# Sorting the experts by rows on VectorE instead of GpSimd, loading the second place's rows first, and another order of VectorE's closing branch

## The chip, the cores and the metric

One core of a Trainium2 chip runs the kernel. The time is device microseconds (us) of one execution, taken as the median of 3 runs. The views and rows below come from one further execution that the hardware profiler recorded. Names as in the profile: PE is TensorE (PEld its weight loads), DVE is VectorE, ACT is ScalarE, POOL is GpSimd, SP is SyncE, which issues most DMAs; a name with q behind it (SPq, DVEq) is the engine's own sequencer.

## The reference

All tensors are float32. 8 sequences of 112 rows and 512 columns go through an attention block (layer norm, keys and values from 375 context rows and the 112 new ones, softmax, output product, residual) and then a mixture of 8 experts with 2 chosen per row:

```python
def _L0_ffn_ref(hidden_states, gate_weight, gate_up_proj, down_proj):
    ...
    router_logits = x @ gate_weight.T
    probs = jax.nn.softmax(router_logits.astype(jnp.float32), axis=-1)
    top_v, top_i = jax.lax.top_k(probs, top_k)
    ...
    def expert_step(acc, inp):
        gu, dp, w = inp
        gate, up = jnp.split(x @ gu.T, 2, axis=-1)
        hidden = jax.nn.silu(gate) * up
        y = hidden @ dp.T
        return (acc + w[:, None] * y, None)
```

Each expert has 2 x 1024 x 512 weights for gate and up and 512 x 1024 for down.

## The kernel before, in words

There is no scheduler: each engine has its own program, written out in the order in which it runs, and the programs meet at semaphores.

**Attention and routing.** The 8 sequences go by in 4 pairs. Matrix products are done in three passes on a high and a low part of each float32 operand. For each pair VectorE picks the two best experts of each row (`topk`) and works out the places of these rows in a DRAM table `slots` (`rows`), which has a stretch for each expert. GpSimd then scatters the normalised rows there with indirect DMAs (`scatter`, L1552), four for each pair but the first.

**Experts.** Each expert is cut into 8 units; a unit is 128 x 1536 weights (`ng`, 768 KB), loaded by SyncE, split by ScalarE (`hi_u` writes `uh`, L787) and VectorE (`lo_u` writes `ul`, L1065) and used by TensorE (`pe_gu` for gate and up, L510 and L512, and `pe_down`, L619 to L621). ScalarE and VectorE work three units ahead of TensorE (`LG = 3`) and four `ng` buffers exist. An expert's rows are loaded into `xe` (514 KB) and transposed on TensorE at units 4 and 6 of the expert ahead of it (`pe_eT`, L308). The first expert is always expert 0; its rows are built on chip ahead of the last scatter (`early`, `pick`), so that its products can begin before `slots` is complete. All other experts stand in an order by their number of rows, most first, and the later places take fewer rows each (`CAPS` 256, 256, 256, 256, 224, 224, 224, 192).

**The order.** TensorE adds up the rows of each expert (`total`), VectorE copies the counts out of PSUM (`count`, `filled`, semaphore `counted`), and GpSimd sorts in `places()`: key = 8 x count + tie, a table of which key is above which, ranks, a table of places, and from it `order`, an expert's number for each place (semaphore `order_ok`). This takes 18 small instructions behind its last scatter, nearly all of them waiting for the one ahead, and three that fill a table of the `CAPS`. GpSimd goes on in the same function to `mosti` (`most_ok`), which says whether an expert has more rows than its place takes. SyncE loads the rows of expert 0 (`load_xe(0, 0)`; only their weights and row numbers are used), waits for `order_ok`, reads the second place's expert into a register and loads its rows, then enters a loop that reads four places and loads the units of those experts, unit 7 of expert 0 among them:

```python
for a in range(2):
    sp.wait_ge(scattered[a], sent(a, PAIRS))
sp.wait_ge(early_T, 2)
load_xe(0, 0)
sp.wait_ge(order_ok, 1)
...
load_xe(sp.snap(placed(1) * ER), 1)
```

**The ending.** Were an expert to have too many rows, a large loop for the rest would run; every engine has it behind a branch on `mosti`. VectorE decides ahead of the last two units (14 and 15 of the last pair of experts); `finish()` is what it does for these and for the last output rows.

Of the kernel before, what the change touches and what calls it, by code (L numbers as in the profile page):

```python
# [4 lines left out]
F32 = mybir.dt.float32  # L5
# [38 lines left out]
def build_kernel(nc, x, ctxT, ctxn, w_all, gwt, units, out):  # L44
# [3 lines left out]
    with stack:  # L48
        def sem(name):
            return stack.enter_context(nc.semaphore(name))  # L50
# [15 lines left out]
        def sb(name, shape, dt):  # L66
            offset = top[0]
            top[0] += size(shape, dt)
            return at(name, shape, dt, offset)
# [15 lines left out]
        aspare = sb("aspare", [1, 1], F32)  # L85
        flags = sb("flags", [1, 64], F32)
# [48 lines left out]
        tie = table("tie", [1, NE], F32)  # L135
# [349 lines left out]
        counted, sort_step, order_ok = sem("counted"), sem("sort_step"), sem("order_ok")  # L485
        UB = 2 * IT
# [574 lines left out]
        def _(dve):  # L1061
# [341 lines left out]

            def looped(first, last, f):
                before = chain[0] + chain[1]
                per = LINKS[f.__name__]
                with dve.Fori(first, last) as p:
                    chain[0], chain[1] = before + (p - first) * per, 0
                    f(p, True)
                    assert chain[1] == per, (f.__name__, chain[1])  # L1410
                chain[0], chain[1] = before + (last - first) * per, 0
# [6 lines left out]
            dve.wait_ge(counted, 1)  # L1418
# [18 lines left out]
            links = list(chain)  # L1437
            with dve.If(longest > CAP):
# [11 lines left out]
            chain[0], chain[1] = links  # L1450
            short[0] = 0
            finish()

        @block.gpsimd
        def _(pool):
# [99 lines left out]
            def body(p, more):  # L1555
# [3 lines left out]
                if p == 0:  # L1559
# [3 lines left out]
                    lo_v(1, 1)  # L1563
                else:
# [35 lines left out]
            def places():  # L1600

                g_.memset(tie[:, 0:1], 65536.0).then_inc(sort_step, 1)
                g_.tensor_scalar(tie[:, 1:NE], iota8[0:1, 1:NE], -1.0, None, ALU.mult).then_inc(sort_step, 1)
                done[0] += 2
                for first in range(NE):
                    if first == 0 or CAPS[first] != CAPS[first - 1]:
# [4 lines left out]
                step(g_.tensor_scalar(key[:, :], count[:, :], 8.0, None, ALU.mult))  # L1611
                step(g_.tensor_tensor(key[:, :], key[:, :], tie[:, :], ALU.add))
                step(g_.tensor_tensor(above[:, :, :], key[:, :].unsqueeze(1).to_broadcast([1, NE, NE]),
                                      key[:, :].unsqueeze(2).to_broadcast([1, NE, NE]), ALU.subtract))
                step(g_.tensor_scalar(above[:, :, :], above[:, :, :], 0.0, 1.0, ALU.max, ALU.min))
                total_of(rank, above)
                step(g_.tensor_tensor(at_place[:, :, :], rank[:, :].unsqueeze(1).to_broadcast([1, NE, NE]),
                                      iota8[0:1, :].unsqueeze(2).to_broadcast([1, NE, NE]), ALU.subtract))
                step(g_.tensor_tensor(at_place[:, :, :], at_place[:, :, :], at_place[:, :, :], ALU.mult))
                step(g_.tensor_scalar(at_place[:, :, :], at_place[:, :, :], 1.0, -1.0, ALU.min, ALU.mult))  # L1620
                step(g_.tensor_scalar(at_place[:, :, :], at_place[:, :, :], 1.0, None, ALU.add))
                step(g_.tensor_tensor(named[:, :, :], at_place[:, :, :],
                                      iota8[0:1, :].unsqueeze(1).to_broadcast([1, NE, NE]), ALU.mult))
                total_of(orderf, named)
                g_.tensor_copy(order[:, :], orderf[:, :]).then_inc(order_ok, 1)
# [61 lines left out]
        def _(sp):  # L1687
# [102 lines left out]
            sp.wait_ge(early_T, 2)  # L1790
            load_xe(0, 0)
# [6 lines left out]
            load_xe(sp.snap(placed(1) * ER), 1)  # L1798

# [96 lines left out]
```

## Time and profile before

| | |
|---|---|
| median of 3 runs | 442.25 us (441.88 to 442.41) |
| the profiled execution | 442.55 us, of which its span 440.5 us |
| busy in the span | PE 426.7 us (97%), DVE 341.6 (78%), ACT 252.0 (57%), POOL 114.3 (26%) |
| mean granted TensorE clock | 0.993 of full speed |
| DMA | 90.41 MB, 205 GB/s in the mean |

The span runs from the first to the last instruction. The busy shares are means over the whole span; a busy PE is not a PE at its peak, since matmuls are pipelined and their ends are modelled.

### The profile page before, as it was taken

The page shows a single profiled execution, that of the slowest core. Times are in us where ns is not written, and L with a number is a line of the kernel's source. Part 1 is how long each engine was busy: PE and PEld are TensorE (multiplying, and loading weights), DVE is VectorE, ACT ScalarE, POOL GpSimd, SP SyncE. Part 2 cuts the span into 40 slices and gives each one's busy share as a digit, 9 for nine tenths or more (in the row PEclk, how much of TensorE's full clock was granted, in tenths as well). Part 3 has the DMA queues.
Part 4 walks back from the last instruction along what each step waited for, and adds up shares of the span by engine and source line. Part 5 has one row for each costly group of instructions (what it writes and reads, how often), then busy time and mean ns, then how long its engine had stood idle before and what let it go on. Part 6 is the DMA issues. An engine that isn't in the chain of part 4 may idle for free.

```text
span 440.5 us, 6782 instructions
## 1 busy us (share of the span) xinstructions
PE 426.7 (97%) x2456; PEld 365.2 (83%) x2456; DVE 341.6 (78%) x657; ACT 252.0 (57%) x428; POOL 114.3 (26%) x164
## 2 busy tenths in 40 slices
PE   8999999999998999799999999999999999999993
PEld 6978988888886788588888888888888888888881
DVE  5865656755757778769889898889999999998862
ACT  4566536634554566457656656665766666657630
POOL 7062071272418448700200300300300300300331
PEclk9999999999999999999999999999999999999998
DMA  8998997324595285485956974875885875966511
GB/s 267 353 314 248 260 178 228 153 78 148 192 141 226 99 286 168 118 341 211 268 186 199 229 241 150 237 249 177 195 297 184 246 267 178 270 216 200 133 37 39
DMA packets 27624, 90.41 MB, mean 205 GB/s; under 512 B 2656, under 2 KB 8800, under 8 KB 27584
## 3 DMA queue, kind: packets, MB, share of 16 engines
q1 hardware_dynamic: 24288, 81.96, 58.6%
q0 software_dynamic: 3296, 7.95, 8.5%
q8 instruction: 21, 0.34, 0.3%
q14 instruction: 19, 0.16, 0.1%
HBM read 75.78 MB, written 14.12 MB: 204 GB/s over the span
## 4 chain that ended last, share of the span: by engine, by line
PE 83%; DVE 6%; POOL 4%; ACT 3%; issue 2%; DMA 1%; POOLq 0%; SPq 0%; DVEq 0%
PE T L510 11%; PE PJ L510 10%; PE T L512 5%; PE PJ L512 5%; PE T L308 3%; PE PJ L295 3%; PE SC L619 3%; PE PJ L297 3%; PE PJ L296 3%; PE SC L620 3%; PE SC L621 3%; DVE ul L1065 2%; PE SC L341 2%; ACT uh L787 2%; PE SC L325 2%
## 5 line engine op out<-in xcount | busy, mean ns | idle before, releaser
L1065 DVE TENSOR_TENSOR ul<-ng,uh 128x1536 fp32r<-128x1536 f32 (+1 forms) x64 | 111.4, 1741 | 10.3 <-ACT uh L787 7.6
L787 ACT ACTIVATE uh<-ng 128x1536 fp32r<-128x1536 f32 x64 | 94.6, 1478 | 5.6 <-DMA ng<-in_units 5.6
L510 PE MATMUL T<-eb,uh 128*128 128x512 f32 (+2 forms) x248 | 83.6, 384 | 0.0
L510 PE MATMUL PJ<-eb,uh 128*128 128x512 f32 (+2 forms) x248 | 83.1, 383 | 0.0
L512 PE MATMUL T<-eb,ul 128*128 128x256 f32 (+2 forms) x248 | 67.2, 271 | 0.0
L512 PE MATMUL PJ<-eb,ul 128*128 128x256 f32 (+2 forms) x248 | 67.1, 270 | 0.0
L1647 POOL DMA_INDIRECT out<-ys,yidx x14 | 24.5, 1750 | 157.9 <-ACT ys L987 155.8
L510 PEld LDWEIGHTS T<-eb,uh 128*128 128x128 f32 x248 | 46.6, 188 | 8.2
L510 PEld LDWEIGHTS PJ<-eb,uh 128*128 128x128 f32 x248 | 46.6, 188 | 8.1 <-issue 0.3
L512 PEld LDWEIGHTS T<-eb,ul 128*128 128x128 f32 x248 | 47.0, 189 | 1.3
L512 PEld LDWEIGHTS PJ<-eb,ul 128*128 128x128 f32 x248 | 47.0, 190 | 1.3
L1518 POOL TENSOR_TENSOR vl<-vs,vh 128x512 fp32r<-128x512 f32 (+1 forms) x24 | 31.6, 1353 | 11.7 <-DVE xr L1173 9.7
L1005 ACT ACTIVATE hs<-gs 128x256 f32<-128x256 f32 (+2 forms) x63 | 25.0, 397 | 11.2 <-DVE gs L1368 10.8
L1389 DVE TENSOR_TENSOR hf<-us,hs 128x256 f32<-128x256 f32 (+2 forms) x63 | 25.6, 407 | 4.3 <-ACT hs L1005 2.4
L787 ACT ACTIVATE us<-PJ 128x256 f32<-128x256 f32 (+2 forms) x32 | 11.8, 368 | 28.8 <-PE PJ L512 28.7
L1391 DVE TENSOR_TENSOR hl<-hf,hh 128x256 fp32r<-128x256 f32 (+2 forms) x64 | 25.9, 405 | 2.2
L619 PE MATMUL SC<-uh,hh 128*128 128x512 f32 x64 | 26.6, 415 | 0.0
L620 PE MATMUL SC<-ul,hh 128*128 128x512 f32 x64 | 25.5, 398 | 0.0
L621 PE MATMUL SC<-uh,hl 128*128 128x512 f32 x64 | 25.4, 397 | 0.0
L787 ACT ACTIVATE us<-T 128x256 f32<-128x256 f32 (+2 forms) x31 | 11.5, 370 | 24.3 <-PE T L512 24.2
L787 ACT ACTIVATE gs<-PJ 128x256 f32<-128x256 f32 (+2 forms) x32 | 11.7, 366 | 18.1 <-PE PJ L512 17.4
L1552 POOL DMA_INDIRECT slots<-xr,idx x14 | 16.7, 1196 | 18.7 <-issue 17.1
(278 smaller groups left out, 938.9 us busy)
## 6 DMA issues: line engine op xcount, KB each, us to landing
ng<-in_units SPq DMA_DIRECT2D x64, 768.0 KB, 4.6
vs<-in_ctxn SPq DMA_DIRECT2D x8, 768.0 KB, 4.8
kTs<-in_ctxT SPq DMA_DIRECT2D x8, 750.0 KB, 9.9
slots<-zero SPq DMA_DIRECT2D x8, 514.0 KB, 13.9
xe<-slots SPq DMA_DIRECT2D x8, 514.0 KB, 3.7
wTs<-in_weights SPq DMA_DIRECT2D x8, 512.0 KB, 7.8
xt<-in_x SPq DMA_DIRECT2D x7, 256.0 KB, 14.8
out<-xt SPq DMA_DIRECT2D x7, 256.0 KB, 4.7
```

Source lines behind the costliest of these rows:

```text
L510: nc.tensor.matmul(o[:, 0:2 * c].rearrange("p (h s) -> p h s", h=2), wh, both[:, k, :, 0:c], start=k == 0, stop=False)
L512: return nc.tensor.matmul(o[:, 0:c], wl, both[:, k, 0, 0:c], start=False, stop=k == KT - 1)
L619: nc.tensor.matmul(o, hh[b][:, s], wh, start=i == 0, stop=False)
L620: nc.tensor.matmul(o, hh[b][:, s], wl, start=False, stop=False)
L621: last = nc.tensor.matmul(o, hl[b][:, s], wh, start=False, stop=i == IT - 1)
L787: nc.scalar.activation(o, i, ACT.Copy).then_inc(s, 1)
L1005: nc.scalar.activation(hs[b][:, 0:n], gs[b][:, 0:n], ACT.Silu).then_inc(silu_ok, 1)
L1065: v.tensor_tensor(o, whole, hi.bitcast(F32), ALU.subtract).then_inc(s, 1)
L1389: link(v.tensor_tensor(hf[b][:, 0:n], us[b][:, 0:n], hs[b][:, 0:n], ALU.mult))
L1391: v.tensor_tensor(hl[b][:, 0:n], hf[b][:, 0:n], hh[b][:, 0:n].bitcast(F32), ALU.subtract)\
L1518: g_.tensor_tensor(vl[a][0:n, j, :], vs[a][0:n, j, :], vh[a][0:n, j, :].bitcast(F32), ALU.subtract).then_inc(v_lo, 1)
L1647: pool.indirect_dma_start(out[:, :], bass.IndirectOffsetOnAxis(yidx[0:r, e, t:t + 1], 0), ys[0:r, t, :], None, compute_op=ALU.add).then_in ...
```

## The change

`tie` gets memory of its own, 32 bytes in each partition, which moves all tensors behind it by as much. GpSimd fills it in the first pair. VectorE sorts in seven instructions, `sort()`, between the last part of unit 2's low half and its first sum for unit 0, where it had waited for its own count. GpSimd's `places()` keeps what follows the order. SyncE waits for the order first, loads the second place's rows, and then those of expert 0. VectorE's `finish()` moves into a first branch of its own, taken as fall-through when no expert is too long, and the loop's branch comes behind it.

```diff
+        tie = sb("tie", [1, NE], F32)
...
-        tie = table("tie", [1, NE], F32)
...
+            def sort():
+
+                dve.wait_ge(tie_ok, 1)
+                link(v.scalar_tensor_tensor(key[:, :], T[2][0:1, 0:8], 8.0, tie[:, :], ALU.mult, ALU.add))
+                link(v.tensor_tensor(above[:, :, :], key[:, :].unsqueeze(1).to_broadcast([1, NE, NE]),
+                                     key[:, :].unsqueeze(2).to_broadcast([1, NE, NE]), ALU.is_gt))
+                link(v.reduce_sum(rank[:, :], above[:, :, :], AX.X))
+                link(v.tensor_tensor(at_place[:, :, :], rank[:, :].unsqueeze(1).to_broadcast([1, NE, NE]),
+                                     iota8[0:1, :].unsqueeze(2).to_broadcast([1, NE, NE]), ALU.is_equal))
+                link(v.tensor_tensor(named[:, :, :], at_place[:, :, :],
+                                     iota8[0:1, :].unsqueeze(1).to_broadcast([1, NE, NE]), ALU.mult))
+                link(v.reduce_sum(orderf[:, :], named[:, :, :], AX.X))
+                v.tensor_copy(order[:, :], orderf[:, :]).then_inc(order_ok, 1)
+
...
-            dve.wait_ge(counted, 1)
+            sort()
             sum_g(0, 0)
...
             links = list(chain)
+            with dve.If(longest < CAP + 1):
+                finish()
+            chain[0], chain[1] = links
+            short[0] = 0
             with dve.If(longest > CAP):
                 finish()
                 short[0] += 1
...
-            chain[0], chain[1] = links
-            short[0] = 0
-            finish()
...
                     lo_v(1, 1)
+                    g_.tensor_scalar(tie[:, :], iota8[0:1, :], -1.0, None, ALU.mult).then_inc(wtie, 1)
+                    pool.wait_ge(wtie, 1)
+                    g_.memset(tie[:, 0:1], 65536.0).then_inc(tie_ok, 1)
...
                 pool.wait_ge(counted, 1)
-                step(g_.tensor_scalar(key[:, :], count[:, :], 8.0, None, ALU.mult))
-                step(g_.tensor_tensor(key[:, :], key[:, :], tie[:, :], ALU.add))
...
-                total_of(orderf, named)
-                g_.tensor_copy(order[:, :], orderf[:, :]).then_inc(order_ok, 1)
+                pool.wait_ge(order_ok, 1)
...
+            sp.wait_ge(order_ok, 1)
...
+            load_xe(sp.snap(placed(1) * ER), 1)
             sp.wait_ge(early_T, 2)
             load_xe(0, 0)
-            sp.wait_ge(order_ok, 1)
...
-            load_xe(sp.snap(placed(1) * ER), 1)
```

VectorE before, from the counts to its first unit (the numbers behind a name tell buffers apart; `gs` to `hl` is the work on one unit of the hidden layer):

```order
231 L1415 COPY count<-T 1x8 [waits total]
232 L1416 CAST filled<-T 1x8
233 L1065 TENSOR_TENSOR ul_188<-ng_169,uh_180 128x512
234 L1368 TENSOR_TENSOR gs_196<-PJ,gs_196 128x256 [waits g_copy,counted]
235 L1387 TENSOR_TENSOR us_198<-PJ,us_198 128x256 [waits u_copy]
```

And VectorE in the changed kernel at the same place:

```order
232 L1431 CAST filled<-T 1x8
233 L1066 TENSOR_TENSOR ul_188<-ng_169,uh_180 128x512
234 L1408 SCALAR_TENSOR_TENSOR key<-T,tie 1x8 [waits tie_ok]
235 L1409 TENSOR_TENSOR above<-key 1x64 [waits vchain]
236 L1411 TENSOR_REDUCE rank<-above 1x8 [waits vchain]
237 L1412 TENSOR_TENSOR at_place<-rank,iota_53 1x64 [waits vchain]
238 L1414 TENSOR_TENSOR named<-at_place,iota_53 1x64 [waits vchain]
239 L1416 TENSOR_REDUCE orderf<-named 1x8 [waits vchain]
240 L1417 CAST order<-orderf 1x8 [waits vchain]
241 L1369 TENSOR_TENSOR gs_196<-PJ,gs_196 128x256 [waits g_copy]
```

Seven instructions stand ahead of the sum of unit 0, each of them waiting for the one ahead of it.

SyncE before, behind its last unit loads that need no order (`xe_172` is the buffer of even places, `xe_173` that of odd ones):

```order
42 L1760 DMA ng_169<-in_units 128x1536 [waits u_lo]
43 L1776 DMA xe_172<-slots 128x2x514 [waits scattered1,early_T,scattered0,x2_out]
44 L1796 TENSOR_LOAD order [waits order_ok]
45 L1796 ISA x2
46 L1776 ISA
47 L1776 DMA xe_173<-slots 128x2x514
48 L1820 UNCONDITIONAL_BRANCH
```

And SyncE in the changed kernel:

```order
42 L1762 DMA ng_169<-in_units 128x1536 [waits u_lo]
43 L1796 TENSOR_LOAD order [waits scattered1,order_ok,scattered0,x2_out]
44 L1796 ISA x2
45 L1778 ISA
46 L1778 DMA xe_173<-slots 128x2x514
47 L1778 DMA xe_172<-slots 128x2x514 [waits early_T]
48 L1822 UNCONDITIONAL_BRANCH
```

The two loads have changed places, and the wait for the scatters now stands ahead of the read of the order.

VectorE's ending in the changed kernel (before it, the branch L1438 stood directly ahead of the `finish()` that belongs to the loop for the rest, and the usual one stood behind that loop, some 300 rows on):

```order
644 L1453 COMPARE_AND_BRANCH
645 L1369 TENSOR_TENSOR gs_196<-PJ,gs_196 128x192 [waits g_copy]
...
653 L1447 SCALAR_TENSOR_TENSOR ys<-R,xe_173,so_far 128x512 [waits y_mm,far_in]
654 L1447 SCALAR_TENSOR_TENSOR ys<-T,xe_173,so_far 64x512 [waits y_mm]
655 L1453 UNCONDITIONAL_BRANCH
656 L1457 COMPARE_AND_BRANCH
```

The sum of unit 14 follows its branch at once, and two branches now stand behind the last output rows.

## Rows read from the trace of the kernel before

**Rows 1.** The page's part 4: shares of the chain that ended last
```profile
PE 83%; DVE 6%; POOL 4%; ACT 3%; issue 2%; DMA 1%; POOLq 0%; SPq 0%; DVEq 0%
```

**Rows 2.** That chain in order of time: start us, us, what
```profile
180.02 0.27 POOL order L1625
...
181.69 3.77 DMA xe<-slots
```

**Rows 3.** Timeline of TensorE: start, us, engine line op out<-in [idle before <-releaser]
```profile
169.50 0.40 PE L619 MATMUL SC<-uh,hh 128*128 128x512 f32 x1
...
185.51 1.12 PE L308 MATMUL R<-ident,xe 128*128 128x128 f32 x4 [3.22 <-DMA xe<-slots]
...
188.76 0.40 PE L510 MATMUL T<-eb,uh 128*128 128x512 f32 x1
...
195.74 0.60 PE L308 MATMUL T<-ident,xe 128*128 128x128 f32 x4
196.10 0.48 PE L619 MATMUL SC<-uh,hh 128*128 128x512 f32 x1
...
197.57 0.39 PE L510 MATMUL T<-eb,uh 128*128 128x512 f32 x1
```

**Rows 4.** Busy us by stretch: PE, PEld, DVE, ACT, POOL, then granted clock, DMA, GB/s
```profile
186.00:187.00 1.00, 1.00 (x5) 0.90 (x5) 0.00 (x0) 0.00 (x0) 0.00 (x0) 0.50 0.85 154
```

**Rows 5.** SyncE's waits: who waited for whom, us, times, longest
```profile
SPq L1789 <- DMA slots<-xr,idx: 9.9, 1, 9.9
...
SPq L1796 <- POOL order L1625: 3.9, 1, 3.9
```

**Rows 6.** Timeline of SyncE: its DMA issues
```profile
176.00 6.10 SPq L1776 DMA_DIRECT2D xe<-slots  x2
```

**Rows 7.** DMA issues one by one: KB each, us from issue to landing
```profile
early<-slots SPq DMA_DIRECT2D x1, 514.0 KB, 4.3
...
xe<-slots SPq DMA_DIRECT2D x1, 514.0 KB, 6.7
...
ng<-in_units SPq DMA_DIRECT2D x1, 768.0 KB, 4.1
```

**Rows 8.** Timeline of ScalarE: unit 7 of the first expert
```profile
189.29 1.49 ACT L787 ACTIVATE uh<-ng 128x1536 fp32r<-128x1536 f32 x1 [5.62 <-DMA ng<-in_units]
```

**Rows 9.** Timeline of VectorE, from the last routing to its first units
```profile
159.77 0.19 DVE L1193 TENSOR_TENSOR mask<-iota,ix 128x32 f32<-128x32 f32 x1
...
164.97 0.67 DVE L1065 TENSOR_TENSOR ul<-ng,uh 128x512 fp32r<-128x512 f32 x1
166.91 0.42 DVE L1368 TENSOR_TENSOR gs<-PJ,gs 128x256 f32<-128x256 f32 x1 [1.27 <-ACT gs L787]
...
168.68 0.42 DVE L1391 TENSOR_TENSOR hl<-hf,hh 128x256 fp32r<-128x256 f32 x1
...
194.65 0.42 DVE L1391 TENSOR_TENSOR hl<-hf,hh 128x256 fp32r<-128x256 f32 x1
```

**Rows 10.** Timeline of all engines in the third pair's routing, VectorE and GpSimd
```profile
132.12 7.52 POOL L1518 TENSOR_TENSOR vl<-vs,vh 128x512 fp32r<-128x512 f32 x6 [5.18 <-DVE xr L1173]
...
135.97 1.21 DVE L1197 TENSOR_TENSOR mboth<-mask 128x16 bf16<-128x16 f32 x1
```

**Rows 11.** Timeline of GpSimd: the last scatter
```profile
168.05 1.09 POOL L1552 DMA_INDIRECT slots<-xr,idx  x1 [0.30 <-issue]
```

**Rows 12.** The chain that ended last, at VectorE's closing branch
```profile
425.72 2.78 issue
```

**Rows 13.** Timeline of TensorE at the end
```profile
430.46 0.50 PE L619 MATMUL R<-uh,hh 128*128 128x512 f32 x1 [0.49 <-DVE hl L1391]
```

**Rows 14.** Sequencer instructions by line: ns min/median/max, first and last start us
```profile
L48 DVEq DRAIN  x1: 834/834/834, 433.5 to 433.5; - x1
L48 POOLq DRAIN  x1: 5928/5928/5928, 434.4 to 434.4; - x1
...
L774 PEldq COMPARE_BRANCH  x1: 3509/3509/3509, 432.3 to 432.3; - x1
```

More of the change, by code:

```diff
@@ L485, in build_kernel @@
         counted, sort_step, order_ok = sem("counted"), sem("sort_step"), sem("order_ok")
+        wtie, tie_ok = sem("wtie"), sem("tie_ok")
         UB = 2 * IT
@@ L1600, in places @@
             def places():
-                g_.memset(tie[:, 0:1], 65536.0).then_inc(sort_step, 1)
-                g_.tensor_scalar(tie[:, 1:NE], iota8[0:1, 1:NE], -1.0, None, ALU.mult).then_inc(sort_step, 1)
-                done[0] += 2
                 for first in range(NE):
@@ L1610, in places @@
                 pool.wait_ge(counted, 1)
-                step(g_.tensor_scalar(key[:, :], count[:, :], 8.0, None, ALU.mult))
-                step(g_.tensor_tensor(key[:, :], key[:, :], tie[:, :], ALU.add))
[L1613 to L1623, printed above, removed]
-                total_of(orderf, named)
-                g_.tensor_copy(order[:, :], orderf[:, :]).then_inc(order_ok, 1)
+                pool.wait_ge(order_ok, 1)
                 step(g_.tensor_tensor(capped[:, :, :], at_place[:, :, :].rearrange("o p e -> o e p"),
@@ L1789, in _ @@
                 sp.wait_ge(scattered[a], sent(a, PAIRS))
-            sp.wait_ge(early_T, 2)
-            load_xe(0, 0)
             sp.wait_ge(order_ok, 1)
@@ L1798, in _ @@
             load_xe(sp.snap(placed(1) * ER), 1)
+            sp.wait_ge(early_T, 2)
+            load_xe(0, 0)
             def experts(it, names, row2=0, row3=0, more=True):
```

## The prediction

> **What bounds the kernel now.** The page's chain of the work that ended last comes first: TensorE holds 83% of it [rows 1]. So an edit on another engine counts only where that engine lets TensorE stand still, or at the very end, where TensorE has finished. The same chain in order of time shows two such places. One is the start of the experts: the chain leaves TensorE for GpSimd's last scatters and its sort, whose last step (`order`) ends at 180.28 us, goes through SyncE to the load of the second place's rows, issued at 181.69, and comes back with their landing 3.77 us later [rows 2]. The other is VectorE's closing branch, and comes below.
>
> TensorE's own timeline shows the price of the first. It stands idle for 3.22 us until 185.51, ahead of the transposes of `xe` [rows 3]. Then it is slow: the granted clock is 0.50 in the next stretch, the 1.2 GHz level [rows 4]. The four transposes and the six products behind them take 188.76 - 185.51 = 3.25 us; the same ten matmuls at full clock, two units later, take 197.57 - 195.74 = 1.83 us [rows 3]. So the stop costs 3.22 + 1.42 = 4.64 us. Matmuls start a little ahead of the modelled end of the one before, so the true gap is nearer 3.35 than 3.22; I count 4.7. From there to the last expert the chain stays on TensorE, so what it gains there is still gained at the end.
>
> **What the sort's move is worth.** SyncE waited twice there: for the scatters until 176.00, when it issued the rows of expert 0, and then 3.9 us for the order [rows 5, 6]. The order can therefore come no earlier than the scatters let it be used: of the roughly 13 us by which the order itself moves, only about 4.3 count. From the order's end to the issue of the rows it took 181.69 - 180.28 = 1.41 us [rows 2]; this stays, as reading the register is now behind the scatters. The second place's rows are then issued at 176.00 + 1.41 = 177.41.
>
> They take 3.77 us alone [rows 2]. Now the rows of expert 0 follow some 0.4 us behind, on the same queue. Two rows bound what that does: the early rows, with 256 KB issued behind them, took 4.3, and the slowest load of expert rows, amid unit loads and a scatter-add, 6.7 [rows 7]. I take 4.3, since nothing but the follower is under way: landing at 181.7. TensorE wants them where its wait began, 185.51 - 3.22 = 182.3. The whole stop goes, with 0.6 us to spare: **4.7 us**. At 6.7 they land at 184.1, TensorE waits 1.8 and, if its clock falls as before, loses up to 1.4 more; 1.5 to 2.9 us are left.
>
> What is late next is unit 7 of expert 0, which was issued behind the loop's four register reads and landed 4.1 us after its issue [rows 7]; ScalarE had waited 5.62 us for it until 189.29 [rows 8], so it was issued at about 185.2, 3.5 behind the second place's rows. Now two loads, 0.4 each, stand ahead of the same reads: issue at 177.41 + 0.4 + 3.5 = 181.3, 3.9 earlier. ScalarE's and VectorE's chain behind it moves by those 3.9, TensorE's by 4.7. Before, the hidden layer of unit 5 was ready at 194.65 + 0.42 = 195.07 [rows 9] and TensorE came to it at 196.10 [rows 3]: 1.03 of slack, of which 0.8 is used. I deduct 0.1, and 0.6 at most if unit 7 lands as much later as the early rows did.
>
> **What the sort costs VectorE.** Its pause: unit 2's last part ends at 165.64, the first sum begins at 166.91, after 1.27 idle [rows 9]. A small dependent instruction, the 128x32 mask, takes 0.19, with 0.03 to the next [rows 9]. Seven at 0.19 to 0.25 with the gap are 1.4 to 1.7 us; taking 1.55, the sum begins about 0.25 late. The hidden layer of unit 0 then ends at 168.68 + 0.42 + 0.25 = 169.35 [rows 9], and TensorE begins the product on it at 169.50, straight behind its other work [rows 3]. Cost zero; at 1.7 us it would be 0.1. The cover is just those 0.4 us: each tenth beyond is TensorE's.
>
> A dearer price stands in the trace. In the third pair's routing a 128x16 addition took 1.21 us instead of 0.2, while GpSimd was in a run of large subtractions of 1.25 us each [rows 10]: VectorE's small instructions with two SBUF inputs were held, one after the other. In the pause GpSimd issues scatters. Beside the last of them, at 168.05 to 169.14 [rows 11], VectorE's `hl`, also with two SBUF inputs, began at 168.68 and took its usual 0.42 [rows 9]. So I take the small price; the dear one is among the rivals.
>
> GpSimd's two instructions for `tie` go into the pause behind the first pair's subtractions, long ahead of any use, and its 18 sort steps vanish; what is left for it (`mosti`) is needed only at the end. The shift by 32 bytes has no row; I take nothing for it either way.
>
> **The closing branch.** After VectorE's branch the chain shows 2.78 us in which it waits for nothing [rows 12]: the jump over the loop for the rest. A fall-through has the next instruction at hand, so VectorE comes to unit 14 some 2.8 us sooner. But most of that was hidden by TensorE's last product of unit 15: TensorE waited 0.49 us, and its first matmul behind that was slower (0.50 us, 0.40 for the same line elsewhere) [rows 3, 13]. Unit 15's own hidden layer then becomes the next limit and takes back little. I count **0.6 us**, between 0.4 and 0.8, and 0 if a branch not taken stalls as well.
>
> **Sum.** 4.7 - 0.1 - 0 + 0.6 = 5.2. The profiled execution took 442.55, so 437.35 by its own measure; the median of the runs is 0.3 lower, and so I forecast **437.1 us** as the median, 5.1 below 442.25 (1.2%). A difference of 0.2%, 0.9 us, is about the least that can be told from none.
>
> **Rivals.**
> - *The second load crowds the first* (10%). The rows of the second place share the DMA engines with those of expert 0 and land up to 6.7 us after issue: 1.5 to 2.9 gained in the middle, 0.6 at the end, so 438.7 to 440.2. For it: several loads at once did take 6.7 [rows 7]. Against: the early rows lost only some 0.6 to the one behind.
> - *The ending gives nothing* (8%). Either the branch not taken stalls like the taken one, or VectorE, which now has two branches behind its last output, ends last: it drained from 433.5, GpSimd from 434.4 for 5.93 us, to 440.3, and TensorE's own jump took 3.51 [rows 14]. Two such jumps from 433.5 end at 440.5, level with GpSimd. 437.7.
> - *GpSimd's scatters hold three steps of the sort* (4%): `above`, `at_place` and `named`, each with two SBUF inputs, wait for a scatter's issue of 1.1 us, as `mboth` waited for a subtraction [rows 10, 11]. The sum of unit 0 then begins 0.25 + 3.3 late, TensorE stops 3.1 us at 169.50 and pays up to 1.4 for its clock: a gain of 0.7 to 2.1, 440.2 to 441.6. Against: `hl` beside a scatter. The Trainium skill, "SBUF — State Buffer", section "Who interferes with whom", speaks for this one: a VectorE instruction with two SBUF inputs contends there with a GpSimd instruction that reads SBUF, and the later one waits for the whole of the other. The trace agrees for GpSimd's arithmetic (1.21 us) and not for a scatter's issue (0.42 us).
> - *Nothing is gained in the middle* (5%): the scatters land later than at 176.00, since VectorE is busier in the stretch where they are issued. It takes 3.8 us of delay to lose everything. 441.7.
> - *Slower* (3%): all seven steps are held as `mboth` was. At 1.21 each the sort takes 8.5 us, the first sum comes 7.2 late, the hidden layer of unit 0 at 176.3, and TensorE stops 6.8 us at 169.50 and pays 1.4 for its clock: 8.2, less the stop of 4.7 that it replaces and 0.6 of the ending: 2.9 slower, 445.2. It turns from gain to loss where the sort takes more than about 5.6 us, 0.8 for each instruction.
>
> The forecast itself, within about 0.9 us, has 70%. The range 435.9 to 439.5 holds it, the ending without gain and the better half of the first rival: some 83%. Faster by over 0.2% are the forecast, the first two rivals and nearly all of the third: 92%; within 0.2% lie the fourth and the rest of the third: 5%; slower: 3%.
>
> **What would show each step.** Right: the sort ends at about 167.2 and the sum of unit 0 starts there; SyncE's wait for the order is gone and that for the scatters still ends near 176; the second place's rows are issued at 177.4 and land before 182; TensorE goes from 166 to 200 without a stop and at clock 1.00; ScalarE waits about 1.7 us for unit 7 instead of 5.6; VectorE's gap of 3 us at its closing branch is gone and TensorE runs through units 14 and 15. Wrong: a wait of TensorE for `xe` or for unit 5's hidden layer in 182 to 192, one for unit 0's near 169.5, sort steps of 1 us, or a drain of VectorE that ends behind GpSimd's.

## The result and the profile after

The changed kernel takes **435.88 us** in the median of 4 runs (435.63 to 436.07), the kernel before 442.06 beside it (441.79 to 442.41): the ratio is 0.9852, its 95% interval [0.9834, 0.9869]. The gain is 6.2 us where 5.1 were forecast, and the time lies 0.02 us below the forecast's range. The profiled executions took 435.63 and 442.55 us, their spans are 433.8 and 440.5.

The shares of the chain that ended last show what went: TensorE's share grew from 83 to 86%, GpSimd's fell from 4 to 1% [rows 1].

```profile
PE 86%; DVE 5%; DMA 3%; POOL 1%; ACT 1%; issue 1%; SPq 1%; POOLq 0%; DVEq 0%
```

VectorE's timeline shows the sort in its pause. Its first step starts at 164.40 and its last ends at 165.96, 1.56 us, each of the larger steps at 0.21; unit 0's first sum follows at 165.88 (before: 166.91 [rows 9], in an execution that was 1.2 us later at this point). The two lower rows belong to unit 8's rows and to unit 14.

```profile
164.40 0.15 DVE L1408 SCALAR_TENSOR_TENSOR key<-T,tie 1x8 f32<-1x8 f32 x1
...
165.80 0.16 DVE L1417 CAST order<-orderf 1x8 int32<-1x8 f32 x1
165.88 0.41 DVE L1369 TENSOR_TENSOR gs<-PJ,gs 128x256 f32<-128x256 f32 x1
...
195.70 0.68 DVE L1066 TENSOR_TENSOR eb<-T,eb 128x512 fp32r<-128x512 f32 x1
...
420.45 0.36 DVE L1369 TENSOR_TENSOR gs<-PJ,gs 128x192 f32<-128x192 f32 x1 [0.64 <-ACT gs L788]
```

SyncE's waits, its timeline and the landing of two of its loads: the wait for the order [rows 5] is gone, that for the scatters is left. The second place's rows go out at 175.38 and land 3.8 us later; unit 7, the first of the six issues at 179.66, lands in 4.3.

```profile
SPq L1791 <- DMA slots<-xr,idx: 9.4, 1, 9.4
```
```profile
175.38 1.24 SPq L1778 DMA_DIRECT2D xe<-slots  x2
179.66 12.32 SPq L1762 DMA_DIRECT2D ng<-in_units  x6
```
```profile
xe<-slots SPq DMA_DIRECT2D x1, 514.0 KB, 3.8
...
ng<-in_units SPq DMA_DIRECT2D x1, 768.0 KB, 4.3
```

TensorE's timeline answers to [rows 3, 13]. The product on unit 0's hidden layer and the transposes at 180.95 follow without a wait. At 196.52 it waits 0.55 us for `eb`, the split rows of the second half; the profile of before has no wait there. At the end the product on unit 14 has no wait.

```profile
168.31 0.40 PE L620 MATMUL SC<-uh,hh 128*128 128x512 f32 x1
...
180.83 0.28 PE L513 MATMUL PJ<-eb,ul 128*128 128x256 f32 x1
180.95 0.60 PE L308 MATMUL R<-ident,xe 128*128 128x128 f32 x4
...
190.15 0.48 PE L620 MATMUL SC<-uh,hh 128*128 128x512 f32 x1
...
196.52 0.47 PE L511 MATMUL PJ<-eb,uh 128*128 128x512 f32 x1 [0.55 <-DVE eb L1066]
...
424.55 0.41 PE L620 MATMUL R<-uh,hh 128*128 128x512 f32 x1
```

The clock behind the place of the old stop is 1.00 (2.4 GHz), where it was 0.50 [rows 4], and ScalarE's wait for unit 7 has shrunk from 5.62 [rows 8] to 1.46 us:

```profile
181.00:182.00 1.00, 1.00 (x8) 0.91 (x7) 1.00 (x2) 0.38 (x1) 0.00 (x0) 1.00 0.69 264
...
186.00:187.00 1.00, 1.00 (x6) 0.79 (x6) 1.00 (x1) 0.55 (x3) 0.00 (x0) 1.00 1.00 414
```
```profile
184.03 1.49 ACT L788 ACTIVATE uh<-ng 128x1536 fp32r<-128x1536 f32 x1 [1.46 <-DMA ng<-in_units]
```

The sequencer's rows at the closing branches (ns; start in us): the branch ahead of unit 14 takes 55 ns, and unit 14's sum starts at once. The second branch, which is now the one that jumps, is issued at 427.6, and VectorE's drain follows at 430.6, well before GpSimd's ends at 433.6.

```profile
L1453 DVEq COMPARE_BRANCH  x1: 55/55/55, 420.4 to 420.4; - x1
L1457 DVEq COMPARE_BRANCH  x1: 67/67/67, 427.6 to 427.6; - x1
...
L48 POOLq DRAIN  x1: 5154/5154/5154, 428.4 to 428.4; - x1
...
L48 DVEq DRAIN  x1: 63/63/63, 430.6 to 430.6; - x1
```

**Where the 6.9 us between the two profiled executions lie.** Subtract the starts of like products of TensorE. The experts begin 1.18 us earlier (160.23 against 161.41). From the last row product ahead of the second place's rows (180.83; 182.02 before) to the first product of the next unit's output (190.15; 196.10) it takes 9.32 instead of 14.08 us: 4.76 gained. From there to unit 8's first row product (196.52; 201.78 before) 0.69 are lost again, at the closing branch 0.72 gained, and the last scatter's drain on GpSimd is shorter by 0.77 (5.15 against 5.93 us [rows 14]). That is 6.74; the rest lies around the span.

Two of these pieces have no edit in them. Ahead of the experts, VectorE waits for the third pair's scatter; GpSimd's run of subtractions begins when that wait is over, and holds VectorE's small two-input instructions that fall beside it. First before, then after: the wait was 2.68 and 1.72 us, and `mnew` was held in the one and not in the other.

```profile
131.49 0.55 DVE L1173 TENSOR_SCALAR xr<-xt,mv,rs 128x512 f32<-128x512 f32 x1 [2.68 <-DMA slots<-xr,idx]
...
138.34 1.32 DVE L1204 TENSOR_TENSOR mnew<-mboth 128x8 bf16<-128x8 bf16 x1
```
```profile
130.22 0.55 DVE L1174 TENSOR_SCALAR xr<-xt,mv,rs 128x512 f32<-128x512 f32 x1 [1.72 <-DMA slots<-xr,idx]
...
138.28 0.15 DVE L1205 TENSOR_TENSOR mnew<-mboth 128x8 bf16<-128x8 bf16 x1
```

### The profile page after: what moved, and what is told of

The parts are those of the page before. It is cut to its first block, busy times and chain, and to the rows that moved or that the text cites. A ratio compares the mean times of both kernels' runs of the same rounds, so it can differ in the third digit from the quotient of the medians.

```text
span 433.8 us, 6773 instructions
## 1 busy us (share of the span) xinstructions
PE 424.5 (98%) x2456; PEld 363.5 (84%) x2456; DVE 341.7 (79%) x664; ACT 251.9 (58%) x428; POOL 106.6 (25%) x148
## 4 chain that ended last, share of the span: by engine, by line
PE 86%; DVE 5%; DMA 3%; POOL 1%; ACT 1%; issue 1%; SPq 1%; POOLq 0%; DVEq 0%
PE PJ L511 11%; PE T L511 11%; PE PJ L513 6%; PE T L513 5%; PE T L308 3%; PE PJ L295 3%; PE PJ L297 3%; PE PJ L296 3%; PE SC L620 3%; PE SC L622 3%; PE SC L621 3%; PE SC L341 2%; PE SC L325 2%; PE SC L329 2%; PE SC L327 2%; PE R L620 2%
## 5 line engine op out<-in xcount | busy, mean ns | idle before, releaser
L1649 POOL DMA_INDIRECT out<-ys,yidx x14 | 24.5, 1750 | 160.3 <-ACT ys L988 158.1
```

Source lines behind the costliest of these rows:

```text
L1649: pool.indirect_dma_start(out[:, :], bass.IndirectOffsetOnAxis(yidx[0:r, e, t:t + 1], 0), ys[0:r, t, :], None, compute_op=ALU.add).then_in ...
```

## The experiments

All runs are read with the same cuts of TensorE's time. **A** is the last row product ahead of the second place's rows, **B** the first output product of the unit behind their second half, **C** the first row product of unit 8, **D** unit 15's last row product, **E** TensorE's last product. (In the kernel before these start at 182.02, 196.10, 201.78, 429.70, 433.09.) "Standing" is the time from A to the first transpose, less the 0.12 that it takes without a wait. "Slow" is what is left of A to B above 9.33 and the standing. All in us, each from one profiled execution.

| kernel | A to B | standing | slow | B to C | D to E |
|---|---|---|---|---|---|
| before | 14.08 | 3.37 | 1.38 | 5.68 | 3.39 |
| before, again (b_again) | 14.32 | 3.28 | 1.71 | 6.65 | 3.43 |
| before, a third time (b_again2) | 14.38 | 3.42 | 1.63 | 5.67 | 3.64 |
| before, tables shifted (b_shift32) | 15.31 | 3.39 | 2.59 | 5.72 | 3.59 |
| before, new ending (b_end) | 14.50 | 3.27 | 1.90 | 6.66 | 2.69 |
| before, 27 products in the stop (b_idle) | 13.93 | 4.53 | 0.07 | 6.00 | 3.38 |
| the same again (b_idle2) | 13.81 | 4.42 | 0.06 | 6.05 | 3.40 |
| 13 long products (b_idle3) | 13.52 | 3.47 | 0.72 | 6.65 | 3.38 |
| 27 short products (b_short) | 15.44 | 4.58 | 1.53 | 5.68 | 3.45 |
| after | 9.32 | 0 | 0 | 6.37 | 2.67 |
| after, again (a_again, a_again2) | 9.32, 9.33 | 0 | 0 | 5.96, 5.87 | 2.67, 2.66 |
| after, not shifted (a_noshift) | 9.33 | 0 | 0 | 5.81 | 2.67 |
| after, old order of loads (a_oldloads) | 9.33 | 0 | 0 | 6.07 | 2.66 |
| after, old ending (a_oldend, a_oldend2) | 9.33, 9.32 | 0 | 0 | 5.73, 6.22 | 3.51, 3.45 |
| after, unit 7 early (a_unit7; a_unit7b, a_unit7b2) | 9.33; 9.32, 9.32 | 0 | 0 | 5.65; 5.66, 5.65 | 2.67; 2.66, 2.69 |
| after, longer sort (a_long) | 9.32 | 0 | 0 | 5.66 | 2.69 |

### The parts of the change

The 32-byte shift of the tables, added to the kernel before (`flags` from 64 to 72 floats) and taken from the changed one (from 64 to 56):

> The kernel before with one spare table of 32 bytes more, so that all tensors behind it move by 32 bytes as in the change; nothing else. The trace of the changed kernel is 1.2 us ahead before the experts begin, from the point where the third pair's scatter lands (1.0 us sooner after its issue). Theory: the shift does this, since rows then start at other addresses and the scatter's DMAs take less time. Then this kernel gains it alone: 441.1 (0.9 to 1.2 below 442.06). Rival: the landing differs by chance or by GpSimd's two early instructions; then 442.0 to 442.2, no difference.

> The changed kernel with a spare table made 32 bytes smaller, so that all large tensors lie where they lay before the change. Theory of the shift: the 1.0 us is lost again, 436.8 to 437.1. Rival, chance or other instructions: 435.9 as the changed kernel.

Measured: 441.83 us against 441.52 (ratio 1.0009 [0.9991, 1.0026]) and 435.60 (0.9871 [0.9851, 0.9891]). The shift does nothing.

The order of the two loads, turned back in the changed kernel (the rows of expert 0 first):

> The changed kernel with the rows of expert 0 loaded first again, and the order awaited behind them; VectorE still sorts. Theory: the second place's rows go out 0.45 us later, behind the other load, and TensorE had more than that to spare: 435.9, no difference. Rival: the first load crowds the second, TensorE stops again for 0.5 to 2 us and its clock falls: 436.5 to 439.

Measured: 435.33 us, 0.9864 [0.9844, 0.9885], and no wait at the transposes. With the order there in time, it made no difference here which of the two loads goes first. The margin was small, though: the rows landed at 179.70, 0.2 us ahead of TensorE's need at 179.91, where the changed kernel had 1.8 to spare (179.13 and 180.95).

The ending alone, in the kernel before:

```diff
+            with dve.If(longest < CAP + 1):
+                finish()
+            chain[0], chain[1] = links
+            short[0] = 0
             with dve.If(longest > CAP):
                 finish()
...
-            chain[0], chain[1] = links
-            short[0] = 0
-            finish()
```

> The kernel before with the changed order of VectorE's closing branch alone. Theory: the jump's 2.8 us go, TensorE's wait of 0.5 us and its slow first matmul with them: 441.4 (0.6 to 0.7 below 442.06). Rival: a branch not taken stalls as well, or the two branches at the end cost it again: 442.0 to 442.2.

Measured: 441.08 us against 441.52, 0.9991 [0.9974, 1.0007]. And the sort alone, the changed kernel with the old ending, twice, each beside the changed kernel unedited:

> The new sort with the old closing branch: VectorE jumps over the loop again. Theory: TensorE waits about 0.5 us for unit 14's hidden layer as before and is slower in the first product behind it, so the time is 0.6 to 0.9 above that of the changed kernel beside it (436.1 to 437.0), and the middle is as in the changed kernel (9.3 us in the second stretch). Rival (the ending gives nothing by itself, since the last scatter's drain on GpSimd varies by more): within 0.3 of the changed kernel.

> The new sort with the old closing branch, a second time: in the first run TensorE waited 0.61 us for unit 14's hidden layer as expected, the stretch from the last pair to the last product took 3.51 us instead of 2.67, and yet the median (435.9) was 0.35 below the changed kernel's. Theory: the ending gives 0.7 to 0.9 on TensorE, and the difference of these medians was the spread of five executions; now 0.4 to 1.1 above the unedited one. Rival: the gain at the ending is lost again behind TensorE, in the last scatter's drain: again within 0.4 of it, or below.

> The changed kernel once more, unedited, to see what varies between executions of one program. TensorE's time is cut at four products: the last picked product ahead of the experts (160.23 us after, 161.41 before), the last transposed row ahead of the second place's rows (180.83 and 182.02), the first product of the unit behind it (190.15 and 196.10), the first row product behind unit 8's possible wait (196.52 and 201.78). So far the second stretch took 14.08, 15.31 and 14.50 us in three profiles with the old sort and 9.32, 9.33, 9.33 with the new one; the third took 5.68, 5.72, 6.66 and 6.37, 5.81, 6.07. Theory 1 (the gain is the stop, whose price differs from execution to execution between 4.7 and 6.0, less a wait at unit 8, plus the ending): again 9.3 in the second stretch, between 5.7 and 6.4 in the third, while what comes ahead of 160 moves by up to 2 us either way; median 435.3 to 436.2, ratio to before 0.986 to 0.988. Theory 2 (the microsecond beyond the forecast was won ahead of the experts by the change): the first products of the experts come at 162 or earlier in every profile of this kernel.

> The changed kernel, unedited, for comparison on this chip. Theory 1: second stretch 9.3 us, third 5.7 to 6.4, ahead of the experts and in the last drain up to 1 us either way; median 435.3 to 436.3.

Measured with the old ending: 435.90 (0.9873 [0.9856, 0.9890]) and 436.56 (0.9888 [0.9865, 0.9911]); unedited beside them: 436.25 (0.9889 [0.9871, 0.9908]) and 435.29 (0.9863 [0.9841, 0.9886]). On TensorE the ending is the same in each profile: from D to E it takes 3.4 to 3.6 with the jump and 2.7 without, and with the jump the wait for the hidden layer is back, here in the second of the two runs:

```profile
424.30 0.51 PE L620 MATMUL R<-uh,hh 128*128 128x512 f32 x1 [0.54 <-DVE hl L1392]
```

In the times it is not so clear: with the new ending they are 0.4 us faster, 0.35 slower and 1.3 faster. Such groups of runs don't resolve it: the 0.8 us are TensorE's, and how much of them the time gains stays open. The sort with the new order of the loads gives 5.0 to 6.0 us in its two comparisons with before. It is nearly the whole gain.

### What the stop costs

> The kernel before, unedited, profiled again. Theory (the stop's price varies, and the execution the forecast was made from was a cheap one): the second stretch, from the last transposed row ahead of the stop to the first product of the unit behind it, takes 14.3 to 15.5 us, against 14.08 in the profile of the forecast and 9.33 without a stop; the standing still is about 3.3 in each, the rest is clock. Rival (4.7 is this kernel's own price and the edits of the variants made theirs): 14.0 to 14.2 again.

> The kernel before, unedited, profiled a third time; as for the run before it: theory 14.3 to 15.5 us in the second stretch, rival 14.0 to 14.2.

Measured: 442.95 and 441.75 us, one execution each. TensorE's timeline of the first shows the stop as the forecast knew it, and at unit 8 the wait for `eb` that the changed kernel has too:

```profile
184.49 0.91 PE L308 MATMUL R<-ident,xe 128*128 128x128 f32 x4 [3.12 <-DMA xe<-slots]
...
202.06 0.47 PE L510 MATMUL PJ<-eb,uh 128*128 128x512 f32 x1 [0.81 <-DVE eb L1065]
```

So the standing is alike, 3.3 to 3.4 in five profiles with the old sort, and the slow stretch behind it differs: 1.4 in the execution of the forecast, the shortest, 1.6 and 1.7 in the two others of the same kernel, 1.9 and 2.6 in the variants. In the longest (b_shift32) the transposes begin at 183.30, and the clock is 0.50 for some 5.6 us behind them; before it was back some 3 us behind 185.51 [rows 3, 4]:

```profile
186.00:187.00 1.00, 1.00 (x4) 0.81 (x3) 0.00 (x0) 0.00 (x0) 0.00 (x0) 0.50 1.04 369
187.00:188.00 1.00, 1.00 (x4) 0.81 (x4) 0.00 (x0) 0.00 (x0) 0.00 (x0) 0.50 0.93 375
```

Is the slow clock the stop's doing, and what is it worth by itself? Four kernels put products that nobody reads into the stop of the kernel before:

```diff
+                    if isinstance(it, int) and nxt == 1 and t == 0:
+                        pe.wait_ge(e_lo, 2 * nxt + t)
+                        pe_idle(R, 27)
                     if t == 0:
                         pe.wait_ge(xe_in[(e + 1) % 2], 16 * (it + e + 1))
```

> The kernel before, with 27 warm-up products of TensorE (128x256, into the bank that the transposes write next, 0.11 us each at full clock, read by nobody) put into its stop ahead of the second place's rows; nothing else is changed and the sort stays on GpSimd. Theory: the stop costs 3.3 us of standing still and 1.4 to 2.7 us of slow clock behind it. With TensorE kept busy the granted clock stays 1.00 in 183 to 190 and only the standing still is left: the second stretch takes about 9.33 + 3.3 = 12.6 us instead of 14.1 to 15.3, and the kernel gains 1.3 to 2.5 us on before (439.0 to 440.2). Rival (the slow stretch comes from the loads that run at the same time, 276 to 420 GB/s there, or from the scatter-heavy stretch ahead): the clock falls all the same, and nothing is gained.

> The kernel before with 27 warm-up products in TensorE's stop, a second time. First run: clock 1.00 from 178 to 196, but the second place's rows landed 6.30 us after the order's end (5.1 to 5.2 in three other profiles of the old sort), the second stretch took 13.93 us, and the gain was 0.9 us, its interval touching none. Theory: the clock stays at 1.00 again, the stretch takes 9.33 plus the standing still alone (12.6 with rows that land as usual, 13.9 if they land late again), and the time is 0.5 to 2 us below that of before. Rival: the warm-up products themselves hold the rows back, so that the landing is late each time and the gain is about 0.9 at most.

Measured: 440.95 against 441.87 (0.9985 [0.9967, 1.0003]) and 441.90 against 441.99 (1.0005 [0.9980, 1.0030]). The clock stayed at 1.00 in both, here in the second, so the stop had lowered it and not the loads beside it. But the rows landed late, and TensorE stood longer:

```profile
180.22 3.12 PE L517 MATMUL R<-ident 128*128 128x256 bf16 x27
184.63 0.66 PE L308 MATMUL R<-ident,xe 128*128 128x128 f32 x4 [1.30 <-DMA xe<-slots]
```
```profile
185.00:186.00 1.00, 1.00 (x7) 0.86 (x6) 0.00 (x0) 0.00 (x0) 0.00 (x0) 1.00 1.01 375
```

Two more kernels ask why, with 13 products of 512 columns instead (`zero` as both operands), and with 27 of 16 columns (`ident[:, 0:8]` as the moving operand):

> The kernel before, with 13 products of 128x512 on zeros in TensorE's stop (2.8 to 2.9 us) instead of 27 of 128x256: as much work, half the instructions, so that the instruction packet of q8 comes later, behind the rows' landing. Theory (the packet delayed the rows): the rows land in 3.6 to 3.8 us, TensorE stands or idles 3.3 us in all, the clock stays at 1.00 (if products on zeros hold it up as others do), the second stretch takes 12.6 to 12.8 us, and the kernel is 1 to 2 us faster than before. Rival (a busy TensorE holds the rows' landing back): 4.7 again and no gain. Also possible: the packet still falls into the landing, then the two cannot be told apart here.

> The kernel before, with 27 products of only 16 columns in TensorE's stop: as many instructions as in the first filled version, but TensorE is done with them in some 1 to 2 us. Theory (the packet delayed the rows): q8's packet falls into the landing again and the rows take 4.6 to 4.8 us, though TensorE stands idle for most of it; second stretch 15 us or more with the slow clock. Rival (the busy TensorE): rows in 3.6 to 3.8 us.

Measured: 442.92 against 442.93 (1.0001 [0.9983, 1.0019], on a chip where both are slower), and 443.19 in one execution. With 27 short ones, TensorE idle for most of the stop, the rows again landed late, in 5.0 us, and a packet of the instruction queue q8 fell among theirs (the clock, too, was at 0.50 again behind the stop); with 13 long ones, TensorE busy, they landed in 3.8 and the packet came later. First the short ones, the queue (in 182 to 183 us) and their landing, then the long ones:

```profile
q8 instruction: 1, 0.02, 7.6%
...
xe<-slots SPq DMA_DIRECT2D x1, 514.0 KB, 5.0
```
```profile
xe<-slots SPq DMA_DIRECT2D x1, 514.0 KB, 3.8
```

It is the instruction packet that goes with the late landing, then, and not the busy TensorE. And the kernel with the long products, with the clock at 1.00 and the rows in time, gained nothing either. Its timeline of TensorE (12 of the 13 products are recorded) shows why:

```profile
181.03 2.75 PE L643 MATMUL R<-zero 128*128 128x512 bf16 x12
184.28 0.66 PE L308 MATMUL R<-ident,xe 128*128 128x128 f32 x4 [0.50 <-DMA xe<-slots]
...
194.21 0.50 PE L619 MATMUL SC<-uh,hh 128*128 128x512 f32 x1 [0.40 <-DVE hl L1396]
...
200.86 0.47 PE L510 MATMUL PJ<-eb,uh 128*128 128x512 f32 x1 [0.80 <-DVE eb L1070]
```

Two waits took its place, for the hidden layer of unit 5 and for `eb` at unit 8. Both hang on unit 7, which SyncE still loads behind the late order. The slow clock alone is thus worth next to nothing in the old kernel: from A to C it takes 19.9 to 20.2 us in the three kernels that were filled with large products (in two of them with late rows), and 19.8, 21.0 and 20.1 in the three profiles of before.

The reason is a second path beside the stop. From the landing of unit 7 to C it takes 12.5 us (12.51 to 12.59) in fifteen profiles: in eight of the nine with the old sort, whether the clock behind the stop was 0.50 or 1.00, and in all seven with the new one that leave unit 7 and the sort as the change has them. (With the short products it took 13.6, as TensorE itself came later.) In the changed kernel the chain that ended last runs along this path:

```profile
179.66 4.34 DMA ng<-in_units
184.03 1.50 ACT uh L788
...
195.78 0.61 DVE eb L1066
196.52 0.47 PE PJ L511
```

In the forecast's profile both paths end together: unit 7 lands at 189.26, C follows 12.5 us later without a wait. So to shorten the stop alone would not have brought C forward there, and what sets the three profiles of before apart is unit 7's own load more than the slow stretch: it landed 4.1, 5.3 and 4.2 us after its issue. The change gains there because it moves the rows and unit 7 together. No run moved unit 7 alone in the old kernel.

### The wait that is left, and the cover of the sort

Unit 7 is loaded ahead of the register reads, one unit further ahead than in the changed kernel:

```diff
-            load_ahead(0, range(LG))
+            load_ahead(0, range(LG + 1))
...
-                    uu = u + LG + NG
+                    uu = u + LG + NG + 1
```

> The changed kernel with unit 7 of the first pair of experts loaded ahead of the order's register reads, in the place where units 0 to 2 of every load-ahead stand, instead of behind the reads. Theory: unit 7's chain (scatter landing, four register reads, its load, ScalarE, VectorE, the first expert's next rows) is what TensorE waits for at unit 8 (0.73 us after, 0.2 to 0.5 in two variants). With the load early, the wait of ScalarE for unit 7 (1.46 us) and TensorE's at unit 8 go: third stretch 5.7 us, time 0.1 to 0.7 below the changed kernel. Rival (the wait at unit 8 hangs on the loads of unit 8 or on ScalarE's own load, not on unit 7's): third stretch unchanged at 5.8 to 6.4 and no gain, or the further load ahead of the second place's rows makes these late.

Measured: 436.05 us, 0.9878 [0.9859, 0.9897]. That is 0.2 below the changed kernel beside it, which these groups can't tell from none. The wait at unit 8 has gone (5.65 from B to C), and another has come, for rows of a later place, which are now issued behind one load more:

```profile
349.81 0.66 PE L308 MATMUL SC<-ident,xe 128*128 128x128 f32 x4 [1.04 <-DMA xe<-slots]
```

In the next version the later places' rows are loaded one unit earlier in SyncE's loop (at `u == IT`, and ahead of the last unit's load):

> Unit 7 of the first pair loaded ahead of the register reads once more, with the loads of the later experts' rows put one unit further forward in SyncE's loop, so that they stand behind the same unit's load as in the changed kernel. In the version without that, TensorE's wait at unit 8 had gone (third stretch 5.65 us) but a wait of 1.04 us for the rows of a later expert came up at 349.81 us, since these were issued behind one load more. Theory: both waits gone; third stretch 5.7, the long stretch from 196 to 423 as in the changed kernel, and 0.1 to 0.7 us below the changed kernel beside it. Rival: some other load is displaced, and it is no faster than the changed kernel.

> The changed kernel with unit 7 loaded early and the later experts' rows moved forward, a second time: 435.51 in six executions, against 435.86 as the mean of 15 executions of the changed kernel. Theory: 0.3 us faster, as the wait at unit 8 (0.0 to 0.7, on average some 0.3) is gone: 435.0 to 435.9. Rival: no difference.

Measured: 435.52 (0.9869 [0.9846, 0.9893]) beside 435.29 for the changed kernel on that chip, and 435.21 (0.9852 [0.9826, 0.9879]). Both waits are gone from the profiles, 0.1 to 0.7 us of TensorE, and the times don't show it. This is the version with the fewest stops; that it is faster than the changed kernel isn't shown.

Last, the sort made longer: its last sum is done seven times.

> The changed kernel with the last sum of the sort done seven times instead of once (six more instructions of 0.21 us and their gaps, some 1.4 us, on VectorE ahead of the first expert's first sum; the result is the same). The forecast said that the sort is covered by 0.4 us of slack, 0.25 of it used, and that each tenth beyond is TensorE's. Theory: VectorE's first sum begins about 1.4 later, TensorE stands still about 1.1 to 1.2 us ahead of the product on unit 0's hidden layer, and part of it is given back, as the wait at unit 8 (0.3 to 0.7) shrinks; 0.5 to 1.1 us slower than the changed kernel beside it if the clock stays at 1.00, up to 1.4 more if so short a stop lowers it. The order's load is not later, as SyncE waits for the scatters until 174. Rival (the cover is larger than 0.4, TensorE doesn't need the hidden layer then): no wait and no loss.

Measured: 436.94 us, 0.9900 [0.9875, 0.9924], 1.65 above the changed kernel beside it. TensorE waits where the forecast said that its cover ends, and the first product behind the wait is a little slower, no more:

```profile
167.65 0.28 PE L513 MATMUL T<-eb,ul 128*128 128x256 f32 x1
169.00 0.50 PE L620 MATMUL SC<-uh,hh 128*128 128x512 f32 x1 [1.07 <-DVE hl L1392]
```

The row product ahead of it starts at 167.65, and without a wait the next starts 0.12 behind, so 1.45 us more of sort made TensorE 1.23 late, and 0.2 was still covered. (The 1.07 count from the modelled end of that product.) As expected, the wait at unit 8 vanished in exchange (5.66): counted from the start of the experts, C comes 0.6 to 1.1 us later than in the three profiles of the unedited kernel. The 1.65 of the medians are more than that and than the 0.5 to 1.1 expected; two groups of six executions don't show why.

## Why the prediction was wrong

**What bounds it: right, but not all of it.** The rows of the second place were TensorE's stop, the order was their last releaser, and what TensorE had gained at C it still had at D (227.92 us in both profiles of the pair). But the stop was one of two paths through this place; the other, by unit 7, was just as long in the forecast's profile.

**The sort on VectorE: right.** Seven steps in 1.56 us (forecast 1.55), none held by a scatter, the sum 0.15 us later than before relative to the start of the experts, TensorE untouched. The cover was as said: these 0.15 and the 0.2 that the longer sort found left are about the 0.4 of the forecast. The rivals of held steps are out: the two-input steps take 0.21 us each beside the scatters. The Trainium skill's rule of who holds whom ("SBUF — State Buffer", section "Who interferes with whom") agrees with the trace in the third pair's routing (`mnew` 1.32 against 0.15 us above), and not at the scatters.

**SyncE and the loads: right in kind, better in size.** Reading the register and issuing took 1.0 us instead of 1.41 behind the scatters' wait, and the rows landed in 3.8 instead of 4.3, so TensorE had them with room to spare.

**The stop and what is late next: the step that failed, a mis-sized term.** "The whole stop goes, with 0.6 us to spare: 4.7 us", less a deduction of 0.1, makes 4.6. The deduction was judged at one consumer of unit 7's chain, unit 5's hidden layer, where it had 1.03 us of slack. There are two, and at the second, unit 8's rows, it had none: C stands 12.5 us behind unit 7's landing before the change and after it. So what TensorE gains from A to C is what unit 7 gains. In the pair of profiles that is 4.76, less 0.69 for the wait at unit 8 (`eb` at 195.70 was ready at 196.38, TensorE had been there at 195.97): 4.07, less than forecast. Elsewhere it is more, as the forecast's execution was one in which unit 7 landed quickly (4.1 us; 5.3 to 5.5 in three others of the old sort). Over the three profiles of each kernel, unedited, A to C takes 19.76, 20.97, 20.05 before and 15.69, 15.28, 15.20 after: 4.9 gained. Over all five with the old sort and nothing in the stop, and all seven with the new sort and unit 7 as the change has them, it is 20.6 against 15.3: 5.3.

**The ending: 0.6 forecast, 0.7 in the pair** (0.8 on the means of D to E). The branch that falls through takes 55 ns, and VectorE's jump at its end, some 2.9 us, lies beside GpSimd's drain. The Trainium skill, "Runtime: NRT & Kernel Launch", section "Instruction fetch mechanics", says that a taken branch with a target outside the fetched window waits for a fetch. The trace agrees: 72 ns for the old branch instruction, and 2.78 us behind it [rows 12], in which the only DMA packet is one of 8 KB on an instruction queue (q14).

**What failed with it is the width: "The forecast itself, within about 0.9 us".** The sum gave the pieces without an edit no term and no width. In the two profiled executions these made 1.95 us of the difference, by chance as far as the other profiles show: 1.18 ahead of the experts, 0.77 in the last drain. Over all profiles the experts begin between 159.3 and 161.4 with the old sort (160.3 in the mean of nine) and between 159.2 and 161.2 with the new one (159.9 in the mean of eleven), and the drain takes 5.1 to 6.5 us. The forecast was made from the execution that was the latest of all in the first (161.41), and no lower end was set for what a usual one saves there. The medians of before lay at 441.5, 441.6, 441.9, 442.0 and 442.9 in five later groups of 11 to 23 runs, so a few runs fix the start to no better than half a microsecond. Of the 1.2 us between 437.1 and 435.88, 0.2 are that start (442.06 beside the changed kernel, 442.25 in the forecast), 0.3 to 0.7 the stop's term, 0.2 the ending, and the remaining 0.2 to 0.6 can't be told from the spread of the medians. The three comparisons of the unedited kernels give 6.2, 5.6 and 6.3 us by their medians.

## What to carry to other kernels

A price read from one execution holds for that execution: where the profile shows a wait for a transfer, or a slow stretch behind a stop, cut the time at like instructions in two or three profiles, and give the pieces that no edit touches a width of their own. And when a late value releases two things, follow both to every consumer, and look for the place where they meet again: taking away the visible loss on the one (here TensorE's clock) gave nothing as long as the other (the next unit's load) was late, and the loss that remained came out at the second consumer.

## What the runs showed of the hardware

- **An instruction fetch may hold up a load.** In three kernels with 27 more matmuls a packet of q8 fell among the rows of the second place, and these landed in 4.7 to 5.0 us; without it, with the old sort, in 3.6 to 3.8 in six. The load of unit 7 says less: a packet of q8 fell into it in six profiles of the old sort, and it landed in 5.3 to 5.5 us in three of them, in 4.1 to 4.4 in the other three, and in 4.1 to 4.4 without one. In the changed kernel the page has 21 such packets with 0.34 MB, 16 KB each:

```profile
q8 instruction: 21, 0.34, 0.3%
```

The Trainium skill, "Runtime: NRT & Kernel Launch", section "Instruction fetch mechanics", has the instructions refilled in blocks of 16 KiB over a DMA queue of the sequencer's own, and calls the cost mostly hidden. The size agrees; here the load that TensorE waits for landed about 1.1 us later with such a packet in it. That the packet is the cause rests on these placements and isn't shown; how it would hold the rows stays open.

- **A wait of 1.07 us left the clock at 1.00** (the longer sort), a stop of 3.3 brought it to 0.50 for a stretch that cost 1.4 to 2.6 us from A to B, and products that nobody reads, 2.8 to 3.1 us of them, kept it at 1.00 through the same stop.
